# Layer norms of a graph network: reductions over seven buckets at once, or mean-and-variance instructions bucket by bucket

### What does this kernel compute?

```python
def _layernorm(x, axis=-1, eps=1e-05):
    m = jnp.mean(x, axis=axis, keepdims=True)
    v = jnp.var(x, axis=axis, keepdims=True)
    return (x - m) / jnp.sqrt(v + eps)

edge_index = jnp.stack([src, dst])
x = _layernorm(x + _L0_gnn_ref(x, node_vec, edge_weight, edge_attr_64, edge_index, ...))
x = _layernorm(x + _L1_gnn_ref(x, src, dst, ...))
return x
```

### What was edited?

Each step computes, per bucket, six partial statistics (`bn_stats`) and from them mean and variance (`bn_aggr`). ScalarE takes the square root of the variance plus epsilon, with no division by 128 and no square of its own. Subtraction of the mean and multiplication with the reciprocal become one operation per bucket, with two scalars per partition. `r_` keeps its values, where it was centred in place before.

```diff
     if normed:
-        r_, sq, st_ = sb("r", W), sb("sq", W), sb("stats", [P, 4, SB])
+        r_, sq = sb("r", W), sb("sq", W)
+        parts, moments, dev = sb("parts", [P, SB, 6]), sb("moments", [P, SB, 2]), sb("dev", [P, 2, SB])
...
-        def square(i):
-            act.wait_ge(centred, i + 1)
-            nc.scalar.activation(sq[:], r_[:], ACT.Square).then_inc(squared, 1)
-
         def deviation(i):
             act.wait_ge(var_ready, i + 1)
-            nc.scalar.activation(st_[:, 3, :], st_[:, 2, :], ACT.Sqrt, bias=c["eps"][:, 0:1], scale=1.0 / D).then_inc(sd_ready, 1)
+            nc.scalar.activation(dev[:, 0, :], moments[:, :, 1], ACT.Sqrt, bias=c["eps"][:, 0:1]).then_inc(sd_ready, 1)
...
             if normed and inside:
-                nc.vector.tensor_reduce(st_[:, 0, :], r_[:], AX.X, ALU.add).then_inc(mean_ready, 1)
-                dve.wait_ge(mean_ready, 2 * i + 1)
-                nc.vector.tensor_scalar(st_[:, 1, :], st_[:, 0, :], 1.0 / D, None, ALU.mult).then_inc(mean_ready, 1)
-                dve.wait_ge(mean_ready, 2 * i + 2)
-                nc.vector.tensor_tensor(r_[:], r_[:], st_[:, 1, :].unsqueeze(2).broadcast_to(W), ALU.subtract).then_inc(centred, 1)
+                for j in range(SB):
+                    m = nc.vector.bn_stats(parts[:, j, :], r_[:, j, :])
+                m.then_inc(mean_ready, 1)
+                dve.wait_ge(mean_ready, i + 1)
+                for j in range(SB):
+                    m = nc.vector.bn_aggr(moments[:, j, :], parts[:, j, :])
+                m.then_inc(var_ready, 1)
             if prepare and i > 0:
                 leak(i - 1, 0)
-            if normed and inside:
-                dve.wait_ge(squared, i + 1)
-                nc.vector.tensor_reduce(st_[:, 2, :], sq[:], AX.X, ALU.add).then_inc(var_ready, 1)
             if prepare and i > 0:
                 leak(i - 1, 1)
             if normed and inside:
                 dve.wait_ge(sd_ready, i + 1)
-                nc.vector.reciprocal(st_[:, 0, :], st_[:, 3, :]).then_inc(rsd_ready, 1)
+                nc.vector.reciprocal(dev[:, 1, :], dev[:, 0, :]).then_inc(rsd_ready, 1)
                 dve.wait_ge(rsd_ready, i + 1)
-                final = h_[i % 2][:] if prepare else xall[:, span(i), :]
+                dve.wait_ge(var_ready, i + 1)
+                final = h_[i % 2] if prepare else xall[:, span(i), :]
...
-                nc.vector.tensor_tensor(final, r_[:], st_[:, 0, :].unsqueeze(2).broadcast_to(W), ALU.mult).then_inc(h_ready, 1)
+                for j in range(SB):
+                    m = nc.vector.tensor_scalar(final[:, j, :], r_[:, j, :], moments[:, j, 0:1], dev[:, 1, j:j + 1], ALU.subtract, ALU.mult)
+                m.then_inc(h_ready, 1)
```

More of the change, by code:

```diff
@@ L1284, in node_stage @@
     x_turned, xT_ready, skip_ready, x_biased = sem("x_turned"), sem("xT_ready"), sem("skip_ready"), sem("x_biased")
-    den_ready, out_ready, r_ready, summed, mean_ready, centred = sem("den_ready"), sem("out_ready"), sem("r_ready"), sem("summed"), sem("mean_ready"), sem("centred")
+    den_ready, out_ready, r_ready, summed, mean_ready, _ = sem("den_ready"), sem("out_ready"), sem("r_ready"), sem("summed"), sem("mean_ready"), sem("centred")
     squared, var_ready, sd_ready, rsd_ready, h_ready = sem("squared"), sem("var_ready"), sem("sd_ready"), sem("rsd_ready"), sem("h_ready")
@@ L1378, in take_scores @@
             nc.scalar.activation(trow[p % 2][:, :, D], psW[:, SB * D:SB * D + SB], ACT.Identity, bias=attb[:, 0:1]).then_inc(s_read, 1)
-        def square(i):
-            act.wait_ge(centred, i + 1)
-            nc.scalar.activation(sq[:], r_[:], ACT.Square).then_inc(squared, 1)
         def deviation(i):
             act.wait_ge(var_ready, i + 1)
-            nc.scalar.activation(st_[:, 3, :], st_[:, 2, :], ACT.Sqrt, bias=c["eps"][:, 0:1], scale=1.0 / D).then_inc(sd_ready, 1)
+            nc.scalar.activation(dev[:, 0, :], moments[:, :, 1], ACT.Sqrt, bias=c["eps"][:, 0:1]).then_inc(sd_ready, 1)
         def turn(i):
             if kind == "last":
-                square(i)
                 deviation(i)
@@ L1410, in turn @@
                 nc.scalar.copy(xT[:], view(psT)).then_inc(xT_ready, 1)
-            if i < NSTEP:
-                square(i)
             if i > 0:
```

### Where does the old version spend its time?

One profiled execution on the slowest core, in us unless ns is written; L12 is line 12 of the kernel. 1 busy time (PEld: TensorE's weight loads), 2 busy tenths in 40 slices (PEclk: granted clock), 3 DMA queues, 4 the chain that ended last, 5 costly groups with the idle time before them and its releaser, 6 DMA issues. The chain is left out here.

```text
span 9586.1 us, 150516 instructions
## 1 busy us (share of the span) xinstructions
PE 5081.0 (53%) x31508; PEld 4371.0 (46%) x31509; DVE 6944.8 (72%) x23201; ACT 3441.5 (36%) x10808; POOL 6746.3 (70%) x6988
## 2 busy tenths in 40 slices
PE   4444444544888888888744444444454444444441
PEld 4444433444777767776633333333343333333331
DVE  4887778777998998998666666666655666666666
ACT  1344434443988888888521111111121000000001
POOL 3777777776777777777157777777746777777773
PEclk8666666666999999999855555555565555555555
DMA  6777878776333333334322222222242222222224
GB/s 153 216 230 230 234 235 235 228 230 193 106 106 106 106 106 104 106 106 102 63 50 53 53 53 53 53 53 53 53 43 52 53 53 53 53 53 53 53 53 49
DMA packets 848531, 1013.74 MB, mean 106 GB/s; under 512 B 389819, under 2 KB 680215, under 8 KB 847866
## 3 DMA queue, kind: packets, MB, share of 16 engines
q0 software_dynamic: 276992, 682.58, 28.5%
q1 hardware_dynamic: 514633, 321.44, 11.4%
q10 hardware_dynamic: 56752, 7.85, 0.6%
HBM read 757.74 MB, written 253.64 MB: 106 GB/s over the span
## 5 line engine op out<-in xcount | busy, mean ns | idle before, releaser
L1620 POOL DMA_INDIRECT c_g<-ltab,c_rec x3520 | 3342.4, 950 | 1157.2 <-issue 987.8
L1653 PE MATMUL c_psA<-c_g,c_hot 128*128 128x128 f32 x7040 | 1822.1, 440 | 2670.1 <-DVE c_hot L1698 2670.1
L1653 PEld LDWEIGHTS c_psA<-c_g,c_hot 128*128 128x128 f32 x7040 | 1567.3, 328 | 2924.6 <-DVE acc L1695 2858.4
L1000 POOL DMA_INDIRECT a_g<-kvtab,a_row x1760 | 1688.3, 959 | 566.7 <-issue 464.2
L539 POOL DMA_INDIRECT acc<-kvtab,ks x1664 | 1672.1, 1005 | 506.8 <-issue 501.6
L1673 DVE SCALAR_TENSOR_TENSOR c_junk<-iota,c_rec,regA 128x128 f32<-128x128 f32 x3520 | 1030.9, 349 | 1056.2 <-DMA c_g<-ltab,c_rec 1055.6
L1628 ACT COPY c_rec<-records 128x8 f32 (+1 forms) x880 | 173.0, 197 | 3973.1 <-DVE c_hot L1698 3961.7
L1695 DVE TENSOR_TENSOR acc<-acc,c_psA 128x128 f32 x3520 | 991.1, 282 | 533.7 <-issue 499.8
L1698 DVE TENSOR_SCALAR c_hot<-iota,c_rec,c_gate 128x128 f32<-128x128 f32 x3520 | 1218.7, 347 | 0.0
L612 PE MATMUL e_psT<-ident,e_rec 128*96 128x128 f32 x1664 | 384.3, 393 | 948.0 <-ACT e_rec L562 948.0
L1043 ACT ACTIVATE a_wv<-a_g,a_wv 128x64 f32<-128x64 f32 x3520 | 881.6, 332 | 0.0
(11 more groups left out here) (226 smaller groups left out, 8751.6 us busy)
## 6 DMA issues: line engine op xcount, KB each, us to landing
kvtab<-acc SPq DMA_DIRECT2D x416, 512.0 KB
c_g<-ltab,c_rec POOLq DMA_INDIRECT x3520
e_rec<-in_edge_attr SPq DMA_DIRECT2D x103, 512.0 KB
a_g<-kvtab,a_row POOLq DMA_INDIRECT x1760
acc<-kvtab,ks POOLq DMA_INDIRECT x1664
ltab<-s_trow SPq DMA_DIRECT2D x28, 451.5 KB, 4.0
kvtab<-n_kv SPq DMA_DIRECT2D x14, 899.5 KB, 4.8
a_cut<-breaks SPq DMA_DIRECT2D x440, 4.0 KB
```

What stands on the lines that cost most here:

```text
L1000: nc.gpsimd.indirect_dma_start(out=g[r][:, j, :], out_offset=None, in_=kvtab2, in_offset=bass.IndirectOffsetOnAxis(row[r][:, j:j + 1].bitc ...
L1620: nc.gpsimd.indirect_dma_start(out=g[r][:, j, :], out_offset=None, in_=ltab, in_offset=bass.IndirectOffsetOnAxis(rec[r][:, j, 0:1].bitcast ...
L1653: m = nc.tensor.matmul(psA[r][:, j * D:(j + 1) * D], hot[r % 2][:, j, :], g[r][:, j, 0:D], start=True, stop=True)
```

### How fast was the old version?

| what | us |
|---|---|
| median of three runs | 9597.03 (9591.62 to 9612.82) |
| the profiled execution | 9587.86, span 9586.1 |
| VectorE busy | 6944.8 (72%) |
| ScalarE busy | 3441.5 (36%) |
| TensorE matmul busy | 5081.0 (53%) |
| in 4645 to 4845 us ("attn" node stage within it): TensorE, VectorE, ScalarE busy | 173.62, 157.14, 105.75 |
| in 9480 to 9586 us ("last"): TensorE, VectorE, ScalarE busy | 0.00, 80.16, 18.77 |
| wide reductions, L1559 and L1568, 28 each | 30.4 and 30.5 |
| subtraction L1563, 28; multiplication L1579, 14 and 14 | 30.6; 15.3 and 15.3 |
| idle of VectorE before L1568, until ScalarE's square | 20.9 |

### What did the forecast say?

VectorE was taken to pace the last stage: 5.7 us removed and about 3.8 us added per step, saving 14 x 1.9 = 26 us. With zero from the attention's node stage, the forecast was 9571 us, range 9553 to 9588.

### Faster or slower?

About level: a run takes 0.25% less time than it did.

The kernel after takes 9566.3 us (median of 9 runs, 9562.69 to 9589.64), the kernel before 9591.92 us (9 runs, 9587.38 to 9612.82). The ratio is 0.9975 with a 95% interval of 0.9966 to 0.9984: 25.6 us less, between 15 and 33 us by the interval.

A forecast was written before the change was run, and what follows sets the result against it.

The forecast's parts named there:

- In the last stage VectorE sets the pace and waits for ScalarE alone; what is removed there is worth its time.: Last stage: reductions, subtraction, multiplication, tiny scaling and wait for squares, 5.7 us a step, go; net saving 14 x 1.9 us.
- Short independent instructions overlap.: Last stage, VectorE: successors start 0.26 us later (two-scalar) or 0.20 us (plain); seven subtract-and-scale operations take 1.9 us.
- Prices of the new instructions.: Last stage: seven statistics take 1.1 to 1.4 us, seven aggregations 0.5 to 0.8 us with their final latency.
- Which part carries it.: Last stage: 5.7 us removed, about 3.8 us added, step about 5.5 us; no share named for either half.
- The attention's node stage gains nothing: the longer end of the norm is repaid by a freer ScalarE.: Attention's node stage: loss of 0.3 us a step about repaid by ScalarE, rid of the square; zero, within 4 us.
- That TensorE and ScalarE set that stage's pace beforehand.: Attention's node stage: VectorE already waits 0.61 us for ScalarE before its second leak, so TensorE and ScalarE set the pace.

### Why was the prediction right?

The forecast was 9571 us (9553 to 9588), faster by 26 us in the last stage and nothing in the attention's node stage. Measured were 9566.3 us. **The main cause is the last stage, where VectorE's work and its hand-overs to ScalarE are the whole path: its 14 steps went from 7.38 to 5.71 us, 14 x 1.67 = 23 us, and from its first instruction to the end of the span the stage went from 107.5 to 84.0 us.** With the new norm in that stage alone the kernel took 9568.61 us against 9594.22, the full gain; with it in the attention's node stage alone 9590.74 us, no change that can be measured. The forecast counted from 9597.03 us, the median of three executions; nine gave 9591.92, which makes up for the 5 us between 9571 and 9566.3.

- *In the last stage VectorE sets the pace and waits for ScalarE alone; what is removed there is worth its time.* Right. Two wide reductions, the tiny scaling and ScalarE's square, together 3.43 us of a step from start to start, gave way to 2.09 us of short instructions up to the start of the root. Of these 1.34 us, 0.98 are the square's round trip.
- *Short independent instructions overlap.* Right. Seven statistics took 1.45 us together, at 279 ns each; the subtract-and-scale operations followed each other every 0.256 us, forecast from other instructions of the same kind as 0.26, and seven took 1.88 us, forecast 1.9.
- *Prices of the new instructions.* The aggregations were forecast at 0.5 to 0.8 us and took 0.58. The statistics were forecast at 1.1 to 1.4 us and took 1.45, just above the range: their spacing was 0.195 us, the price of a plain short operation and the upper end of what was allowed for, not the 0.156 us of a seventh of a wide pass. Hence mostly a step of 5.71 us and not 5.5, and 23.5 us and not 26 us in that stage. The measured median moved by 25.6 us, with an interval of 15 to 33 us. That this lies so close to 26 is luck: the interval is too coarse to tell 26 from 23.5, and the trace says 23.5.
- *Which part carries it.* The forecast summed the parts and did not say. With the new statistics and wide subtraction and multiplication in the last stage, the step was 5.59 us; with the old statistics and the fused scaling it was 8.18 us. The gain comes from the mean-and-variance instructions, which also spare the square's round trip; whether another way of sparing it would do as well was not tested. The fused scaling spares one wide pass of 1.12 us but takes 1.91 us instead of the other, and it also gives away that a wide subtraction can run while the root is computed.
- *The attention's node stage gains nothing: the longer end of the norm is repaid by a freer ScalarE.* Right in size and in its cause. Behind the second leaky operation's end, reciprocal and scaling took 2.03 us instead of 1.24, and TensorE's transposes had come after 1.79: 0.24 us too late. But the second bias on ScalarE started 0.31 us sooner after TensorE's product (1.71 us, before 2.02), so that the normed rows were ready 0.07 us ahead of the transposes (0.55 before). These started 5.94 us after the product in both kernels.
- *That TensorE and ScalarE set that stage's pace beforehand.* This step was only partly so. In the steps at full granted clock, TensorE's first product came every 12.09 us, while VectorE's and ScalarE's rows came every 12.19. What set that pace was a loop of VectorE and ScalarE: the subtraction on VectorE released the square, behind it stood ScalarE's copy and bias, and these released VectorE's second leaky operation, behind which VectorE was busy up to the next subtraction. With the square gone the steps became 12.08 us. It was worth 0.11 us in each of four steps. Where the clock fell within the steps they took 13.77 us with either norm, and VectorE's wait before the second leaky operation merely grew, from 1.23 to 2.89 us.

### What carries over to other kernels?

Ask first in which stage an engine's work is the path. The same edit was worth 23.5 us in a stage where every instruction of VectorE lay on it, and nothing that could be measured in a stage where, for the most part, TensorE's work and its granted clock paced the steps.

Count the hand-overs too. Of the 1.67 us that a step of the last stage lost, 0.98 was one square on ScalarE for which VectorE stood idle.

Price short instructions by the time between their starts, taken from a row of independent ones of the same form, and not by their own duration: 0.195 us against 0.279 us for the statistics here, 0.256 against 0.341 us with two scalars per partition. Then price each half of an edit by itself. Here one half carried the gain and the other took a little of it back: wide subtraction and multiplication behind the new statistics gave the shorter step, 5.59 against 5.71 us.

### What did the runs show of the hardware?

- Seven mean-and-variance instructions over 128 elements cost 1.45 us, against 1.09 us for one wide reduction over the same 896 elements; but with seven aggregations of 0.58 us they replace two such reductions, a tiny scaling and a square on ScalarE, 2.09 us for 3.43.
- Spacing of independent short instructions on VectorE: 0.071 us (six elements), 0.195 us (128 elements, statistics), 0.256 us (128 elements, two scalars per partition). The Trainium skill, page "VectorE: DVE Perf Modes", section "The DRAIN you can't avoid", says that the next operation does not start until the pipeline is empty, and that one which isn't held starts earlier. Here it is the second: the trace shows a start 0.195 us after one that lasts 0.279 us.
- In the attention's node stage between none and four steps of an execution's profile ran at a granted clock of 1.00 throughout, with the same code ahead of the stage, and the stage took 212.6 us with four of them and 217.1 or 217.9 us with none. Why is open.
- GpSimd's gather instructions took 0.2 to 0.5% longer in one profiled execution than in another (the median one of the attention 949 ns against 946, 20.6 us in sum over edge pass, attention and convolutions), and the stretches that they fill were 19.9 us longer.
